# State-space tables: made in a stage of their own, or inside the long convolution

**Profile.** The page is one execution under the profiler, slowest core; times in us unless marked ns, Lnnn a source line. Parts: engine busy times, 40 slices in busy tenths (PEclk is TensorE's granted clock), DMA queues, the critical chain, the costliest instruction groups (busy, mean ns, idle before and its releaser), DMA issues. The chain is left out here.

```text
span 4881.5 us, 96138 instructions
## 1 busy us (share of the span) xinstructions
PE 4189.3 (86%) x32171; PEld 3442.7 (71%) x32171; DVE 3542.4 (73%) x7201; ACT 2431.3 (50%) x4157; POOL 1437.8 (29%) x1190
## 2 busy tenths in 40 slices
PE   2699999999999994888888888677677699969998
PEld 0467666666666662888888888555555599958987
DVE  7666767767777666999999997888745466646665
ACT  2366666666666662334333333567666444424342
POOL 0122222222222220222222222000000044448887
PEclk9999999999999997999999999888899899989999
DMA  1111001001000101111111111233399877622331
GB/s 57 54 32 33 29 31 32 29 33 31 30 31 31 33 25 41 44 45 45 45 45 47 49 45 37 87 118 110 115 332 332 264 216 215 207 92 95 99 100 63
DMA packets 464281, 415.09 MB, mean 85 GB/s; under 512 B 21168, under 2 KB 454576, under 8 KB 455856
## 3 DMA queue, kind: packets, MB, share of 16 engines
q1 hardware_dynamic: 459568, 380.15, 25.3%
q10 hardware_dynamic: 4608, 33.56, 1.7%
HBM read 269.19 MB, written 143.39 MB: 85 GB/s over the span
## 5 line engine op out<-in xcount | busy, mean ns | idle before, releaser
L654 DVE TENSOR_REDUCE at_negmax<-at_ps 128x2 f32<-128x512 f32 x1024 | 700.5, 685 | 174.3 <-PE at_ps L436 168.5
L560 ACT ACTIVATE at_probs<-at_ps 128x512 f32<-128x512 f32 x1024 | 612.5, 599 | 411.1 <-PE at_ps L442 402.8
L436 PE MATMUL at_ps<-at_ks,at_qs 64*128 64x256 f32 x2048 | 511.1, 330 | 2.9 <-DVE at_negmax L654 2.2
L442 PE MATMUL at_ps<-at_qs,at_ks 64*128 64x256 f32 x2048 | 509.1, 330 | 0.9 <-ACT at_probs L560 0.9
L2670 POOL TENSOR_TENSOR tm_g_lo<-tm_ge,tm_g_hi 128x512 fp32r<-128x512 f32 x256 | 422.5, 1694 | 73.1 <-DVE tm_g_hi L2714 73.1
L1049 ACT ACTIVATE fp_sg<-fp_ps 128x352 f32<-128x352 f32 x256 | 119.0, 465 | 616.1 <-PE fp_ps L964 616.1
L436 PEld LDWEIGHTS at_ps<-at_ks,at_qs 64*128 64x128 f32 x2048 | 302.1, 185 | 155.4 <-issue 37.3
L590 POOL TENSOR_TENSOR at_vaug<-at_vf,at_bv_row 128x512 f32<-128x512 f32 x64 | 82.1, 1283 | 861.4 <-PE at_ps L476 861.4
L2647 ACT ACTIVATE tm_ge<-tm_ps,tm_b1c 128x512 f32<-128x512 f32 x256 | 176.4, 689 | 292.3 <-PE tm_ps L2606 292.3
L308 PE MATMUL at_ps<-at_qk_hi,at_select 128*128 128x256 f32 x1024 | 317.4, 332 | 3.6 <-ACT at_ks L545 1.6
L476 PE MATMUL at_ps<-at_probs,at_vaug 128*32 128x256 f32 x4096 | 314.3, 390 | 0.7 <-ACT at_probs L560 0.7
(11 more groups left out here) (323 smaller groups left out, 11594.6 us busy)
## 6 DMA issues: line engine op xcount, KB each, us to landing
xs<-cv_xo SPq DMA_DIRECT2D x16, 2048.0 KB, 9.4
lc_xg<-xs SPq DMA_DIRECT2D x32, 1024.0 KB, 11.7
lc_toep<-kpad SPq DMA_DIRECT2D x32, 1024.0 KB, 7.8
ys<-lc_yo ACTq DMA_DIRECT2D x32, 1024.0 KB, 9.3
gt_yl<-ys SPq DMA_DIRECT2D x128, 256.0 KB, 4.6
at_xl<-in_L_attn_x_dram SPq DMA_DIRECT2D x64, 256.0 KB, 2.7
at_xr<-in_L_attn_x_dram SPq DMA_DIRECT2D x64, 256.0 KB, 2.8
x<-at_y SPq DMA_DIRECT2D x64, 256.0 KB, 2.2
```

The lines of the kernel that those rows point to most:

```text
L436: return mm(ps[:, h % 2, q * CHUNK:q * CHUNK + CHUNK], qs[rows, p, h // 2, q * P:q * P + P], ks[rows, p, h // 2, :], start=True, stop=True)
L442: return mm(ps[:, 2 + n % 2, t * CHUNK:t * CHUNK + CHUNK], ks[rows, p, h // 2, t * P:t * P + P], qs[rows, p, h // 2, :], start=True, stop= ...
L560: nc.scalar.activation(probs[:, s % RING].rearrange("p t n -> p (t n)"), ps[:, 2 + s % 2, :], ACT.Exp).then_inc(s_exp, 1)
L654: v.tensor_reduce(negmax[:, h, :], ps[:, h % 2, :].rearrange("p (q k) -> p q k", q=QT), AX.X, ALU.max, negate=True).then_inc(s_max, 1)
```

**Timings so far.**

| | before |
|---|---|
| time, median of three runs | 4891.2 us |
| the profiled execution: its time | 4883.28 us |
| the profiled execution: span | 4881.5 us |
| busy: TensorE / VectorE / ScalarE / GpSimd | 86% / 73% / 50% / 29% of the span |
| first group's taps leave PSUM (first stage) | 39.9 us |
| last group's taps leave PSUM (first stage) | 150.6 us |
| Toeplitz products, first and last start (long convolution) | 3554.2 and 3866.3 us |
| DMA in the slices around 3540 to 3780 us | 332 GB/s, engines 90% busy or more |

**Computes.**

```python
# x (16, 1024, 256) goes through attention, an MLP, this layer (H = 512 channels, N = 8 modes) and an MLP
def _s4d_kernel(log_dt, log_A_real, A_imag, C_re, C_im, L):
    dt = jnp.exp(log_dt)
    A = -jnp.exp(log_A_real) + 1j * A_imag
    C = C_re + 1j * C_im
    dtA = dt[:, None] * A
    Ct = C * (jnp.exp(dtA) - 1.0) / A
    t = jnp.arange(L, dtype=jnp.float32)
    vand = jnp.exp(dtA[:, :, None] * t)
    return 2.0 * jnp.einsum('hn,hnl->hl', Ct, vand).real
...
k = _s4d_kernel(log_dt, log_A_real, A_imag, C_re, C_im, L)
n = 2 * L
y = jnp.fft.irfft(jnp.fft.rfft(x, n=n) * jnp.fft.rfft(k, n=n), n=n)[..., :L]
y = y + x * D[None, :, None]
```

**Patch.** The first stage computes only the parameter columns and stores them, with the zeros of `kpad`. The long convolution loads the columns and makes each group's tables itself. VectorE makes angles five groups ahead and table terms three ahead, ScalarE the sines four ahead, TensorE sums taps and transposes B in two PSUM banks that were unused. ScalarE copies B straight into its spread form `b32`, which GpSimd did before; C stays in SBUF, and GpSimd masks it into `c4`, which ScalarE did before. Taps still go to `kpad` and come back as the Toeplitz load. The 1 MB load of x is in two halves. Not shown below: buffers and semaphores, the removed table loop, the arithmetic of `angles` and `tables` on VectorE, which is that of before.

```diff
-def s4_table_phase(nc, log_dt, log_ar, a_im, c_re, c_im, d_skip, ident_d, ramp_d, head_sum_d, prm_d, kpad, btab, ctab):
+def s4_parameter_phase(nc, log_dt, log_ar, a_im, c_re, c_im, ident_d, prm_d, kpad):
...
-            def step(i, p, turn):
-                sp.wait_ge(s_ct, i + 1)
-                sp.dma_start(ctab[bass.ds(i, 1)].rearrange("o p c t -> p (o c) t"), ct[:, p]).then_inc(s_cst[p], 16)
-                sp.wait_ge(s_bt, i + 1)
-                sp.dma_start(btab[bass.ds(i, 1)].rearrange("o p c t -> p (o c) t"), bt[:, p]).then_inc(s_bst[p], 16)
-                sp.wait_ge(s_ko, i + 1)
-                sp.dma_start(kpad.rearrange("(g h) t -> g h t", h=GH)[bass.ds(i, 1), :, P:].rearrange("o h t -> (o h) t"),
-                             ko[:, p]).then_inc(s_kst[p], 16)
-            steps(sp, step)
             sp.wait_ge(s_z, 16)
             sp.wait_ge(s_prms, 16)
-            for s in (*s_cst, *s_bst, *s_kst):
-                sp.wait_ge(s, 16 * (G // 2))
...
-def long_conv_phase(nc, xs, ident_d, mode_mask_d, prm_d, kpad, btab, ctab, ys):
+def long_conv_phase(nc, xs, d_skip, ident_d, mode_mask_d, ramp_d, head_sum_d, prm_d, kpad, ys):
...
+            def load_x(i, n, half):
+                at = slice(half * (SEGS // 2), half * (SEGS // 2) + SEGS // 2)
+                sp.dma_start(xg[:, n % XB, at], xs[bass.ds(i, 1)].rearrange("o p s c -> p (o s) c")[:, at]).then_inc(s_x[n % XB], 16)
+            def store_kernel(c, p):
+                sp.wait_ge(s_ko, c + 1)
+                sp.dma_start(kpad.rearrange("(g h) t -> g h t", h=GH)[bass.ds(c, 1), :, P:].rearrange("o h t -> (o h) t"),
+                             ko[:, p]).then_inc(s_kst[p], 16)
...
+                for half in range(2):
+                    load_x(i, i, half)
+            for i in range(2):
+                store_kernel(i, i)
+            for i in range(2):
+                sp.wait_ge(s_kst[i], 16)
                 load_toeplitz(i, i)
             for i in range(2, XB):
-                load_x(i, i)
+                for half in range(2):
+                    load_x(i, i, half)
+            store_kernel(2, 0)
             def step(i, n, turn, quarter):
                 p = n % 2
                 if exists(i + XB):
                     sp.wait_ge(s_xc, i * 2 + 2)
-                    load_x(i + XB, n)
+                    load_x(i + XB, n, 0)
                 if exists(i + 2):
-                    sp.wait_ge(s_b32, i + 1)
-                    load_b(i + 2, p)
-                    sp.wait_ge(s_c4, i + 1)
-                    load_c(i + 2, p)
+                    sp.wait_ge(s_kst[p], turn * 16 + 32)
+                if exists(i + XB):
+                    load_x(i + XB, n, 1)
+                if exists(i + 2):
                     sp.wait_ge(s_tm, i + 1)
                     load_toeplitz(i + 2, p)
+                if exists(i + 3):
+                    store_kernel(i + 3, 1 - p)
             steps(sp, step)
         @block.tensor
+            def tables(c, p):
+                pe.wait_ge(s_kc, c + 1)
+                if not before(c, 2):
+                    pe.wait_ge(s_b32, c - 1)
+                mm(ps[0:GH, 6 + p, 0:P], head_sum[:], kc[:, p], start=True, stop=True)
+                for k in range(2):
+                    last = nc.tensor.transpose(ps[:, 6 + p, P + k * P:2 * P + k * P], g[:, p, k, :], ident[:])
+                last.then_inc(s_pe, 1)
+            tables(0, 0)
+            tables(1, 1)
             segment_states(0, 0)
+            tables(2, 0)
             segment_states(1, 1)
             def step(i, n, turn, quarter):
                 across(i, n)
                 if exists(i + 2):
                     segment_states(i + 2, n + 2)
+                if exists(i + 3):
+                    tables(i + 3, 1 - n % 2)
             steps(pe, step)
         @block.scalar
...
-            def spread_c(c, n, turn):
-                p = n % 2
-                act.wait_ge(s_c[p], turn * 16 + 16)
+            def sines(c, p):
+                act.wait_ge(s_ang, c + 1)
                 if not before(c, 2):
-                    act.wait_ge(s_y, c - 1)
-                for h in range(QUAD):
-                    last = nc.scalar.activation(c4[:, p, :, h, :], ct[:, p], ACT.Copy, scale=quad_mask[:, h:h + 1])
-                last.then_inc(s_c4, 1)
-            act.wait_ge(s_mask, 1)
+                    act.wait_ge(s_g, c - 1)
+                nc.scalar.activation(sc[:, p], r[:, p], ACT.Sin, scale=TWO_PI).then_inc(s_sc, 1)
+            def tables_out(c, p, turn):
+                act.wait_ge(s_pe, c + 1)
+                if not before(c, 2):
+                    act.wait_ge(s_kst[p], turn * 16)
+                nc.scalar.copy(ko[:, p, 1:], ps[0:GH, 6 + p, 1:P])
+                nc.scalar.activation(ko[:, p, 0:1], ps[0:GH, 6 + p, 0:1], ACT.Identity,
+                                     bias=d_col[:, bass.ds(c, 1)]).then_inc(s_ko, 1)
+                if not before(c, 2):
+                    act.wait_ge(s_u, c - 1)
+                nc.scalar.copy(b32[:, p].rearrange("p k (h e) -> p k h e", e=40)[:, :, :, 0:MODES],
+                               ps[:, 6 + p, P:3 * P].rearrange("p (k h e) -> p k h e", k=2, e=MODES)).then_inc(s_b32, 1)
+            act.wait_ge(s_exl, 1)
+            nc.scalar.activation(ex[:], ex[:], ACT.Exp).then_inc(s_ex, 1)
+            sines(0, 0)
...
+            act.wait_ge(s_ms, 1)
+            act.wait_ge(s_w, 96)
+            tables_out(0, 0, 0)
+            sines(2, 0)
+            tables_out(1, 1, 0)
             by_channel(0, 0, 0)
+            sines(3, 1)
+            tables_out(2, 0, 1)
             by_channel(1, 1, 0)
-            spread_c(0, 0, 0)
-            spread_c(1, 1, 0)
...
                     nc.scalar.copy(yo[:, p, 4 * q:4 * q + 4, :].rearrange("p h t -> p (h t)"), ps[:, q, :]).then_inc(s_ya, 1)
-                if exists(i + 2):
-                    spread_c(i + 2, n, turn + 1)
+                if exists(i + 4):
...
+                    tables_out(i + 3, 1 - p, turn + 1 + p)
             steps(act, step)
             for b in range(2):
...
-            def spread_b(c, n, turn):
+            def spread_c(c, n):
                 p = n % 2
-                pool.wait_ge(s_b[p], turn * 16 + 16)
+                pool.wait_ge(s_ct, c + 1)
                 if not before(c, 2):
-                    pool.wait_ge(s_u, c - 1)
-                for k in range(2):
-                    last = nc.gpsimd.tensor_tensor(b32[:, p, k].rearrange("p (h e) -> p h e", e=40)[:, :, 0:MODES],
-                                                   bt[:, p, k].rearrange("p (h e) -> p h e", e=MODES),
-                                                   one[:].rearrange("p (h e) -> p h e", e=MODES), ALU.mult)
-                last.then_inc(s_b32, 1)
-            pool.wait_ge(s_ms, 1)
-            spread_b(0, 0, 0)
-            spread_b(1, 1, 0)
+                    pool.wait_ge(s_y, c - 1)
+                for h in range(QUAD):
+                    last = nc.gpsimd.tensor_tensor(c4[:, p, :, h, :], ct[:, n % XB],
+                                                   quad_mask[:, h:h + 1].unsqueeze(2).to_broadcast([P, 2, P]), ALU.mult)
+                last.then_inc(s_c4, 1)
+            pool.wait_ge(s_mask, 1)
+            spread_c(0, 0)
+            spread_c(1, 1)
             def step(i, n, turn, quarter):
                 if exists(i + 2):
-                    spread_b(i + 2, n, turn + 1)
+                    spread_c(i + 2, n + 2)
             steps(pool, step)
         @block.vector
...
             v = nc.vector
+            dve.wait_ge(s_w, 96)
+            v.tensor_tensor(ex[:], ramp[:].unsqueeze(1).to_broadcast([P, G, P]),
...
+            def angles(c, p):
+                if not before(c, 2):
+                    dve.wait_ge(s_sc, c - 1)
+                v.tensor_copy(col[:, p, :], prm[:, :, bass.ds(c, 1)].rearrange("p c o -> p (c o)")).then_inc(s_an, 1)
...
+            def tables(c, n):
...
+                v.tensor_copy(cols[:, p, :], prm[:, :, bass.ds(c, 1)].rearrange("p c o -> p (c o)")).then_inc(s_tc, 1)
+                dve.wait_ge(s_sc, c + 1)
+                if before(c, 1):
+                    dve.wait_ge(s_ex, 1)
+                if not before(c, 2):
+                    dve.wait_ge(s_pe, c - 1)
+                v.tensor_tensor(g[:, p], sc[:, p], ex[:, bass.ds(c, 1)].to_broadcast([P, 2, P]), ALU.mult).then_inc(s_g, 1)
+                dve.wait_ge(s_tc, c * 2 + 1)
+                dve.wait_ge(s_g, c + 1)
+                gr, gi = g[:, p, 0], g[:, p, 1]
+                if not before(c, XB):
+                    dve.wait_ge(s_c4, c - (XB - 1))
+                v.tensor_scalar(kt[:], gi, at(KI), None, ALU.mult)
+                v.tensor_scalar(ct[:, n % XB, 0], gi, at(NPI), None, ALU.mult)
+                v.tensor_scalar(ct[:, n % XB, 1], gi, at(NPR), None, ALU.mult).then_inc(s_tc, 1)
+                dve.wait_ge(s_tc, c * 2 + 2)
```

(142 more changed lines are left out.)

**Forecast.** The prediction took the first stage as serial time that leaves in full, and VectorE as setting the long convolution's new period. 4891.2 - 125 (first stage) + 5 (pace) + 10 (start) = 4781 us, between 4758 and 4810 us.

**After the run.** Change in run time: -2.3%.

The changed kernel takes 4777.67 us in the median (before, measured beside it: 4890.48 us); the ratio is 0.977, 95% interval 0.9759 to 0.9781, so 113 us were gained. In some executions the last MLP takes about 195 us more, whatever the kernel; all times and ratios here leave those out, and where such an execution was the profiled one, it is read here only up to the end of the long convolution, before that stage.

What follows compares the result with a forecast made beforehand.

Steps and rivals of the forecast that it cites:

- The serial stretch: First stage, serial with a barrier behind it: ends near 28 us instead of near 153 us, removing about 125 us.
- The added work fits into the old pace: Long convolution: VectorE's work becomes about 9.2 us a group, period 9.9 us against 9.75 before, 5 us more over 32 groups.
- What set the old pace: Long convolution before: GpSimd waited 8.5 us for B behind x, TensorE for GpSimd; DMA queues nearly full; this limit goes.
- GpSimd beside VectorE: Long convolution: VectorE's period, with its waits and GpSimd beside it, is 9.2 to 10.2 us a group; 9.9 taken.
- The start of the stage: Long convolution's start: grows 10 us by exp, its multiply, first table and HBM round trip, partly hidden behind x loads.
- The way to the other side: Long convolution: broken overlap adds over 4 us a group, 135 us or more, giving 4905 us; slower by over 0.2%: chance 0.02.

**Why the prediction was right.**

The forecast was 4781 us from 4891 us; 4777.7 us was measured. Its terms, in turn:

**The serial stretch: forecast 125 us, measured 127.3 us.** This is the main cause of the outcome. The first stage ended with a barrier after 154.2 us, of which 111 us were one table after another at 3.57 us each, with VectorE busy for 18.0 and TensorE for 7.3 of 20 us; now it ends after 26.9 us. With the old first stage put back before the new long convolution the kernel took 1.0031 of the time before, 4904 to 4913 us, and attention's first load stood at 154.2 us again. So all of the gain is there, and nothing of it in the long convolution, though that lost 256 KB of loads a group and ScalarE was busy 15 us less in it (191.2 against 206.6 us): it got 20.3 us longer.

**The added work fits into the old pace: forecast 9.9 us a group and 5 us more in all, measured 9.8 us (313.5 us from the first to the last Toeplitz product, by 32 groups) and 1.4 us more.** Both 9.8 us and the old 9.75 us are means over the whole stretch; in its steady part a group took 10.3 us before and 10.2 us after, by bytes and rate. VectorE was busy for 101.5 of 200 us in the steady part before and 184.7 of 200 us after, which is 5.2 and 9.4 us a group; the forecast had 5.3 and 9.2 us. So the table work went into idle time, as forecast. That its own program became the limit is true but half of the story. With half of the Toeplitz load left out the DMA engines' share fell from 0.98 to 0.81 and a group still took 10.2 us, VectorE 94% busy and waiting for no other engine: that is VectorE's pace. With VectorE's table operations cut to 8 of 128 columns it was 77% busy and a group took 10.1 us at a DMA share of 0.99: that is the transfers' pace. Either cut alone took 4.5 or 6.7 us from the stage, both together 32.2 us. Even then, at 9.3 us a group, VectorE was 93% busy and TensorE waited for it (13.5 us of 200), its cut operations being stretched beside GpSimd too.

**What set the old pace: the step that was off.** The forecast took the order of loads as the old limit, GpSimd waiting 8.5 us for B behind x and TensorE waiting for GpSimd, and named the queues, "nearly full", only beside it. The windows show the DMA engines full from the start of the old stage (share 1.01 in its first 20.9 us and in its steady part, there at 331 GB/s; 3.41 MB a group make 10.3 us). So B probably came late because all came late; no run changed the old stage, so this rests on the share and the rate alone. The Trainium skill, in "DMA: Bandwidth & Descriptors", Specifications, gives about 358 GB/s as the limit of one core at HBM. The highest rate of any 50 us stretch read here is 339 GB/s (before the change), which doesn't contradict it. Taking B and C away cut the bytes by 7.5%, but the rate at a full share fell from 331 to between 308 and 319 GB/s, so most of that didn't come back as time.

**GpSimd beside VectorE: forecast as a cost, and it is one.** In the changed kernel a 128x128 multiply of VectorE's took up to 0.669 us, 0.395 us in the mean; with the spread of C on ScalarE and GpSimd idle it took 0.282 us at most and 0.281 us in the median. The stretch does not grow with the work: with both cuts in place a multiply of only 128x8 took 0.638 us in the mean, where it took 0.225 us with the tables alone cut. VectorE's copies of y out of PSUM were not stretched (0.680 us in the mean beside GpSimd, 0.684 us with GpSimd idle). The Trainium skill, in "GPSIMD Engine Reference", Specifications, says that GpSimd shares its SBUF interfaces with VectorE, with contention when VectorE's instruction runs in a 2-port mode or has two SBUF inputs. The traces agree that the two hold each other up; which of the two conditions held was not tried. Putting C back on ScalarE shortened the stage by 9.3 us, not by the 27 us by which VectorE's busy time fell, since the transfers' pace lay only 0.3 us a group below (9.9 against 10.2 us).

**The start of the stage: forecast 10 us more, measured 19.3 us.** This is the term that was mis-sized. The exp and its multiply (8.0 us), the first table and the taps' round trip through HBM were counted, and taken to hide in part behind the x loads. They didn't: in ScalarE's program the copies that turn x stand behind the copies of the first two tables, so x was turned 24.3 us after the first load where it had been 5.9 us, though no load of x took over 9.8 us to land. With x of the first group turned before those copies, the stretch to the first Toeplitz product was 9.5 us shorter. The stage was 5.0 us shorter, as x of group 2 then came 9.5 us after ScalarE was free for it and first to last product took 4.6 us more. The whole kernel's time (4779.7 to 4781.1 us) didn't get shorter by an amount that could be told.

**The way to the other side**, table work coming on top of the old pace at over 4 us a group, did not come: the mean pace is 9.75 and 9.8 us. (Its price was also added up loosely: 4891.2 - 125 + 135 is 4901 us, and 4911 us with the 10 us of the start, not 4905.)

Against the forecast the serial stretch gave 2.3 us more, the pace cost 3.6 us less, the other stages and the stage's end came out 3.3 us shorter and the start cost 9.3 us more. These errors offset each other, so the sum, -110 us, lies nearer to the -109.9 us between the two spans than its terms deserve.

**What to carry to other kernels.**

A stage that keeps one engine busy while a barrier holds the others is worth its full length when its work can move under a stage where that engine is idle: here 127 us left and 20 us came back. Size what comes back by two numbers read for the steady part before the change, the idle time of the engine that takes the work and the share of the DMA engines; where both are near full afterwards, relieving one alone shows little: here 4.5 and 6.7 us, and 32.2 us for both. Count the start of the pipeline by the program order of each engine, not by its data.

**What the runs showed of the hardware that was not expected.**

- At a full DMA share the rate was 331 GB/s before and 308 to 319 GB/s in the kernels that load x in halves, store taps between the loads and no longer load B and C. Which of these lowers it was not tried and stays open.
- TensorE's granted clock in the steady part was 1.00 before, 0.94 after and 1.00 again with half of the Toeplitz load left out; 0.94 is the mean of long stretches at 2.4 GHz and short ones at 1.2 GHz. Being busier doesn't explain it: TensorE was busy for 148.4 us of 200 before, 172.9 us after, and 179.9 us at a clock of 1.00 with both cuts. In the changed kernel a Toeplitz product waits for its load 19 times; why the clock falls there is open. That it cost time can't be seen; a group took 10.2 us with the clock at 0.94 and at 1.00.
- Beside GpSimd's multiplies (0.62 to 0.64 us in the mean) a multiply of VectorE's took about as long as one of them, whatever its own size: 0.638 us in the mean for 8 columns, at most 0.669 us for 128. It goes the other way too. With half of the Toeplitz load left out, VectorE's 128x256 product at 3602.27 us started 0.01 us ahead of one of GpSimd's multiplies and kept its 0.416 us, and the GpSimd one took 0.876 us. The one that started first seems to have held the other up; no run tests that by itself.
